# Waits carried by the instructions themselves on four engines of a decoder layer

**Profiler page.** The page is one execution under the profiler, slowest core; times in us unless marked ns, Lnnn a source line. Parts: engine busy times, 40 slices in busy tenths (PEclk is TensorE's granted clock), DMA queues, the critical chain, the costliest instruction groups (busy, mean ns, idle before and its releaser), DMA issues.

```text
span 281.6 us, 8739 instructions; the slowest of 8 cores (279.9 to 281.6 us)
## 1 busy us (share of the span) xinstructions
PE 259.8 (92%) x2747; PEld 150.7 (54%) x2747; DVE 224.1 (80%) x466; ACT 202.6 (72%) x312; POOL 116.8 (41%) x199
## 2 busy tenths in 40 slices
PE   7799987989899899999999999999999899989994
PEld 3656444433334435544344363354432789989993
DVE  1789575599679999888998988989876386798885
ACT  3477744857468578888989868789999577886730
POOL 8048253525105712201002877658885056321332
PEclk9799999999799999999999999999999999999999
DMA  6924240042502688300000222303110040004001
GB/s 137 315 96 115 66 90 0 3 107 53 129 3 58 104 172 167 84 2 2 2 2 2 74 78 81 111 2 107 47 40 0 17 136 3 0 2 152 3 0 40
DMA packets 12779, 18.35 MB, mean 65 GB/s; under 512 B 2992, under 2 KB 6976, under 8 KB 12736
## 3 DMA queue, kind: packets, MB, share of 16 engines
q1 hardware_dynamic: 12592, 17.63, 24.6%
q10 hardware_dynamic: 144, 0.16, 0.3%
HBM read 15.05 MB, written 2.74 MB: 63 GB/s over the span
## 4 chain that ended last, share of the span: by engine, by line
PE 78%; DVE 8%; issue 8%; ACT 3%; POOL 1%; DVEq 1%; POOLq 0%; ACTq 0%
PE ps L693 21%; PE ps L734 13%; PE ps L634 9%; DVE m_raw_c L1199 3%; PE ps L750 3%; PE ps L831 3%; PE ps L823 2%; PE ps L915 2%; PE ps L900 2%; PE ps L917 2%; PE ps L902 2%; PE ps L916 2%; PE ps L901 2%; PE ps L853 2%; PE ps L615 1%
## 5 line engine op out<-in xcount | busy, mean ns | idle before, releaser
L1032 ACT ACTIVATE pt<-ps 128x1024 f32<-128x1024 f32 (+2 forms) x122 | 115.8, 982 | 22.0 <-PE ps L634 9.2
L1199 DVE TENSOR_REDUCE m_raw_c<-ps 128x1 f32<-128x512 f32 x192 | 120.4, 684 | 12.3 <-PE ps L734 10.5
L693 PE MATMUL ps<-pt,vc 128*9 128x256 f32 (+1 forms) x832 | 62.3, 387 | 1.2 <-DVE m_raw_c L1199 0.4
L734 PE MATMUL ps<-kx,qx 64*128 64x512 bf16 x192 | 57.0, 380 | 2.5 <-DVE m_raw_c L1199 0.7
L634 PE MATMUL ps<-qx,kx 64*128 64x256 bf16 (+1 forms) x416 | 45.8, 271 | 1.5 <-ACT pt L1032 0.9
L734 PEld LDWEIGHTS ps<-kx,qx 64*128 64x128 bf16 x192 | 16.4, 93 | 35.5 <-issue 32.8
L1421 POOL TENSOR_TENSOR m_top<-mx,one 128x8 bf16<-128x8 f32 (+1 forms) x18 | 3.6, 200 | 71.3 <-DVE mx L1220 56.5
L634 PEld LDWEIGHTS ps<-qx,kx 64*128 64x128 bf16 (+1 forms) x416 | 19.6, 94 | 19.1 <-issue 15.4
L693 PEld LDWEIGHTS ps<-pt,vc 128*9 128x9 f32 (+1 forms) x832 | 15.6, 89 | 24.2 <-issue 18.8
L961 ACT ACTIVATE ht<-ps,wc 128x256 f32<-128x256 f32 x64 | 25.8, 473 | 2.9 <-PE ps L902 2.3
L1370 POOL TENSOR_TENSOR w_lo<-stage,w_hi 128x512 fp32r<-128x512 f32 x16 | 20.4, 1272 | 2.6 <-DVE m_raw_c L1199 0.4
(11 more groups left out here) (184 smaller groups left out, 447.4 us busy)
## 6 DMA issues: line engine op xcount, KB each, us to landing
stage<-in_w SPq DMA_DIRECT2D x16, 256.0 KB, 2.7
kx<-ck_scr SPq DMA_DIRECT2D x16, 150.1 KB
ck_scr<-k_part SPq DMA_DIRECT2D x18, 128.0 KB, 3.5
comb_rows<-comb_scr SPq DMA_DIRECT2D x8, 256.0 KB, 4.4
kx<-ck_scr SPq DMA_DIRECT2D x16, 100.1 KB
ctx_t<-in_ctx SPq DMA_DIRECT2D x6, 256.0 KB, 6.8
kx<-ck_scr SPq DMA_DIRECT2D x16, 50.0 KB
rows<-in_rows SPq DMA_DIRECT2D x1, 512.0 KB, 7.0
```

The source lines that it names most:

```text
L693: last = mm(o_ps[at:at + VC, q0:S], v[0:r, kt, g * HPG + 2 * j + hd, :], p[0:r, hd, k * nq:(k + 1) * nq], start=(tiles[0] == 0), stop=(kt ...
L734: last = mm(bank(op), qx[b][own, 2 * g + j, qt * P:(qt + 1) * P], kx[b][own, 2 * g + j, c * BANK:(c + 1) * BANK], start=True, stop=True)
L1032: av(pt[k % PT][0:r, :, 0:w], slot_banks(n)[0:r, :, 0:w], ACT.Exp, scale=SCALE).then_inc(exped, 1)
L1199: rmax(raw[:, c:c + 1], bank(op), AX.X).then_inc(emptied(op), 1)
```

**Starting point.**

| | before |
|---|---|
| median of 3 timed runs | 284.05 us (283.37 to 284.2) |
| profiled execution, slowest core | span 281.6 us (the 8 cores: 279.9 to 281.6) |
| instructions, all engines | 8739 |
| TensorE (PE) busy | 259.8 us, 92% of the span |
| VectorE (DVE) busy | 224.1 us, 80% |
| ScalarE (ACT) busy | 202.6 us, 72% |
| GpSimd (POOL) busy | 116.8 us, 41% |
| 100 to 130 us: PE, DVE, ACT busy | 29.29, 27.15, 24.96 us of 30 |
| 270 to 282 us: PE, DVE, ACT busy | 7.24, 7.69, 0.62 us of 12 |

**Task.**

```python
B, S, SE, D, H, FF, E, K = (2, 256, 1601, 128, 16, 512, 8, 2)   # per core; HD = 8
x = _layernorm(x + _attn(x, x, x, ..., True), ln1_g, ln1_b)                  # causal self-attention
x = _layernorm(x + _attn(x, encoder_output, encoder_output, ..., False), ln2_g, ln2_b)
x = _layernorm(x + _moe(x, router_w, router_b, e_w1, e_b1, e_w2, e_b2), ln3_g, ln3_b)

def _attn(q_in, k_in, v_in, ...):
    scores = jnp.einsum('bqhd,bkhd->bhqk', Q, Kp) / jnp.sqrt(jnp.float32(HD))
    a = jax.nn.softmax(scores, axis=-1)                                      # 16 heads of 8 columns
    return jnp.einsum('bhqk,bkhd->bqhd', a, V).reshape(Bq, Sq, Dm) @ wo + bo

def _moe(x, rw, rb, w1, b1, w2, b2):                                         # 8 experts, the best 2 of them weighted
    topw, topi = jax.lax.top_k(jax.nn.softmax(xf @ rw + rb, axis=-1), K)
    h = jax.nn.gelu(jnp.einsum('td,edf->etf', xf, w1) + b1[:, None, :], approximate=False)
    eo = jnp.einsum('etf,efd->etd', h, w2) + b2[:, None, :]
    return jnp.einsum('etd,te->td', eo, combine)
```

**Modification.** A class `Queue` stands between the kernel and an engine. `wait_ge` no longer issues a wait; it keeps the last one asked for, and issues the one kept before it. The next instruction of the engine that is made through the class carries the kept wait itself. A wait for a semaphore value that this engine has waited for before, or for a lower one, is left out. TensorE, ScalarE, VectorE and GpSimd all use it; the DMA queue on SyncE stays as it was.

```diff
+class Queue:
+    def __init__(self, eng):
+        self.eng, self.due, self.seen = eng, None, {}
+    def wait_ge(self, s, n):
+        if self.seen.get(s.name, 0) >= n:
+            return
+        self.seen[s.name] = n
+        if self.due is not None:
+            self.eng.wait_ge(*self.due)
+        self.due = s, n
+    def issues(self, op):
+        def issue(*args, **kwargs):
+            instruction = op(*args, **kwargs)
+            if self.due is not None:
+                instruction._wait_ge(*self.due)
+                self.due = None
+            return instruction
+        return issue
...
         def _(pe):
-            mm, tr = nc.tensor.matmul, nc.tensor.transpose
+            pe = Queue(pe)
+            mm, tr = pe.issues(nc.tensor.matmul), pe.issues(nc.tensor.transpose)
...
-            av, cp = nc.scalar.activation, nc.scalar.copy
             act.dma_start(wc[:, 0:WC_FIRST], a["wc"][:, 0:WC_FIRST]).then_inc(w_first, 16)
+            act = Queue(act)
+            av, cp = act.issues(nc.scalar.activation), act.issues(nc.scalar.copy)
...
-            tt, ts, cp = nc.vector.tensor_tensor, nc.vector.tensor_scalar, nc.vector.tensor_copy
-            stt, rmax = nc.vector.scalar_tensor_tensor, nc.vector.reduce_max
-            nc.vector.memset(zeros[:].bitcast(F32), 0.0).then_inc(zeros_made, 1)
+            dve = Queue(dve)
+            tt, ts, cp = dve.issues(nc.vector.tensor_tensor), dve.issues(nc.vector.tensor_scalar), dve.issues(nc.vector.tensor_copy)
+            stt, rmax, rsum_of = dve.issues(nc.vector.scalar_tensor_tensor), dve.issues(nc.vector.reduce_max), dve.issues(nc.vector.reduce_sum)
...
-            tt, memset = nc.gpsimd.tensor_tensor, nc.gpsimd.memset
+            pool = Queue(pool)
+            tt, memset, iota = pool.issues(nc.gpsimd.tensor_tensor), pool.issues(nc.gpsimd.memset), pool.issues(nc.gpsimd.iota)
```

More of the change, by code:

```diff
@@ L1068, in _ @@
         def _(dve):
-            tt, ts, cp = nc.vector.tensor_tensor, nc.vector.tensor_scalar, nc.vector.tensor_copy
-            stt, rmax = nc.vector.scalar_tensor_tensor, nc.vector.reduce_max
-            nc.vector.memset(zeros[:].bitcast(F32), 0.0).then_inc(zeros_made, 1)
+            dve = Queue(dve)
+            tt, ts, cp = dve.issues(nc.vector.tensor_tensor), dve.issues(nc.vector.tensor_scalar), dve.issues(nc.vector.tensor_copy)
+            stt, rmax, rsum_of = dve.issues(nc.vector.scalar_tensor_tensor), dve.issues(nc.vector.reduce_max), dve.issues(nc.vector.reduce_sum)
+            reduce, recip, memset = dve.issues(nc.vector.tensor_reduce), dve.issues(nc.vector.reciprocal), dve.issues(nc.vector.memset)
+            bn_stats, bn_aggr = dve.issues(nc.vector.bn_stats), dve.issues(nc.vector.bn_aggr)
+            memset(zeros[:].bitcast(F32), 0.0).then_inc(zeros_made, 1)
             def set_up(b):
-                nc.vector.memset(vs[b][:, :, :, HD], 1.0).then_inc(vs_made, 1)
-                nc.vector.memset(vc[b][:, :, :, HD], 1.0).then_inc(vc_made, 1)
+                memset(vs[b][:, :, :, HD], 1.0).then_inc(vs_made, 1)
+                memset(vc[b][:, :, :, HD], 1.0).then_inc(vc_made, 1)
             for b in range(B):
@@ L1148, in stats @@
                 for qt in range(QT):
-                    nc.vector.bn_stats(bst[z][:, b, qt, :], v[:, qt, :]).then_inc(y_stat[z], 1)
+                    bn_stats(bst[z][:, b, qt, :], v[:, qt, :]).then_inc(y_stat[z], 1)
                 dve.wait_ge(y_stat[z], QT * (b + 1))
-                nc.vector.memset(held[:], 0.0)
+                memset(held[:], 0.0)
                 for qt in range(QT):
-                    nc.vector.bn_aggr(mv[z][:, b, qt, :], bst[z][:, b, qt, :]).then_inc(mv_made[z], 1)
+                    bn_aggr(mv[z][:, b, qt, :], bst[z][:, b, qt, :]).then_inc(mv_made[z], 1)
             for op in PLAN:
@@ L1170, in _ @@
                     dve.wait_ge(last4_out, 1)
-                    nc.vector.memset(o_ps, 0.0).then_inc(o_zeroed, 1)
+                    memset(o_ps, 0.0).then_inc(o_zeroed, 1)
                 elif name == "k" and b == 0:
@@ L1230, in _ @@
                     r = rsum[side][:, b, i, :]
-                    nc.vector.reciprocal(r, v[:, :, HD]).then_inc(o_summed, 1)
+                    recip(r, v[:, :, HD]).then_inc(o_summed, 1)
                     dve.wait_ge(o_summed, O_TOK[op[1:]] + 1)
@@ L1268, in _ @@
                         dve.wait_ge(r_exp, 2 * b + 1)
-                        link(nc.vector.reduce_sum, best[:, 0, :], prob, AX.X)
-                        link(nc.vector.reciprocal, best[:, 0, :], best[:, 0, :])
+                        link(rsum_of, best[:, 0, :], prob, AX.X)
+                        link(recip, best[:, 0, :], best[:, 0, :])
                         link(tt, prob, prob, each(best[:, 0, :]), ALU.mult)
@@ L1280, in _ @@
                         k = (i - 4) // 2
-                        link(nc.vector.tensor_reduce, best[:, 2 * k + 1, :], place, AX.X, ALU.min)
+                        link(reduce, best[:, 2 * k + 1, :], place, AX.X, ALU.min)
                         link(tt, r_hot[:, b, k], io, each(best[:, 2 * k + 1, :]), ALU.is_equal)
@@ L1289, in _ @@
                         link(ts, tw[:, 2, :], tw[:, 1, :], 1.0, None, ALU.add)
-                        link(nc.vector.reciprocal, tw[:, 2, :], tw[:, 2, :])
+                        link(recip, tw[:, 2, :], tw[:, 2, :])
                         link(tt, tw[:, 3, :], tw[:, 1, :], tw[:, 2, :], ALU.mult)
@@ L1386, in _ @@
                 elif name == "prepare":
-                    nc.gpsimd.iota(iota8[:], pattern=[[1, E]], base=-E, channel_multiplier=0,
+                    iota(iota8[:], pattern=[[1, E]], base=-E, channel_multiplier=0,
                                    allow_small_or_imprecise_dtypes=True)
```

**Forecast.** TensorE was taken to carry the chain of waits for most of the span, with 78% of it. Some 70 handoffs shortened by 0.06 us each were to take off 4 us, giving 280.0 us, range 276.0 to 284.0.

**Outcome.** The kernel now needs 5.0% less time.

| | before | after |
|---|---|---|
| median of 5 timed runs each | 284.19 us | 270.39 us |
| ratio, 95% interval | | 0.950 (0.947 to 0.954) |
| instructions, all engines | 8739 | 7067 |
| waits standing as instructions: TensorE, VectorE, ScalarE, GpSimd | 868, 567, 429, 211 | 119, 100, 123, 61 |
| instructions that carry a wait: the same order | 0 | 491, 432, 268, 149 |

The account below looks back on a forecast made before the run.

Parts of the forecast that it names:

- The price of one handoff: Closing layer norm: an instruction carrying its last wait takes about 0.06 us out of each handoff whose wait ends last.
- I count 70 as affected: Start, handoffs between maxima and matmuls, routing and end: 70 handoffs shortened by 0.06 us each, 4 us.
- the 8% of "issue": Chain of waits: some 22 us, at 0.1 to 0.13 us per handoff, bounds the handoffs on the chain near 200.
- the stretches that TensorE fills: Most of the 281.6 us: satisfied waits hide behind running matmuls, so removing them is worth close to zero.
- satisfied waits hide: Score-times-value matmuls: second and third groups of eight add 0.43 us each despite own waits, so met waits cost nothing.
- The last two layer norms: End of the kernel: their shortened handoffs give about 0.6 us of the 4 us.
- The way to the other side: TensorE: a carried wait holds the weight load back too; 0.02 us on some 100 matmul groups gives 286 us; slower 0.11.
- the ring of PSUM banks: Three PSUM banks: earlier engines shift the fixed order against them, the other way to a slower kernel; slower 0.11.

**Why the prediction was wrong.**

The prediction took 4 us off (280.0 us, 276 to 284); the kernel took 270.39 us, 13.8 less. The main cause of the 13.8 us: an instruction that carries the wait which ends last starts 0.06 to 0.07 us sooner after its release than one with that wait standing ahead of it, and by an estimate, gain over price, some 200 handoffs on the way to the end were of this kind. What shows the cause is a pair of kernels with nearly the same number of standing waits (1743 and 1739): with each instruction's last wait standing the kernel took 282.38 us, with a wait met long before standing in its place and the last one carried 272.98 us.

- The price of one handoff was right. The prediction took 0.06 us from the last layer norms; over the whole trace it was 0.062 into TensorE (0.104 to 0.042), 0.068 into VectorE, 0.055 to 0.061 into ScalarE and 0.065 into GpSimd.
- The step that failed was the count of handoffs that hold the kernel up, "I count 70 as affected". 13.8 us at 0.065 is about 210; they were not counted one by one. The prediction had bounded the handoffs near 200 by the 8% of "issue" in the chain (time in which an engine waited for nothing that the profile shows) and then took a third of them without a row for it. That the bound lies near 210 is luck, as the last point of this list shows.
- Behind the count stood a second step, the wrong one in mechanism: the stretches that TensorE fills were said to be worth close to zero. Cross-attention gave 7.5 us of 13.2 between two cores at full clock. TensorE was busy for 144.07 of 151 us there, but some 110 of its weight loads started 0.09 to 0.12 us after the release they waited for; 110 times 0.062 is 6.8 us, if every one of them held TensorE up. With TensorE alone changed, the stretch became 5.3 us shorter, with the other three engines alone 2.8. For some 90 of the 110 the matmul before was still on record, so the delay was not idle time.
- That satisfied waits hide was right in the main: three groups of eight score-times-value matmuls in a row have 1.48 us of records before and after, and maxima that follow closely on VectorE stayed 0.598 us apart. With 1336 met waits put in, the kernel lost some 2.3 us, where the prediction expected nothing.
- Carrying and leaving out repeated waits are not equal parts: carrying alone gave 11.8 us, leaving out the repeats alone 1.8 us.
- The last two layer norms were to give about 0.6 us, and did: from their first statistics to the end of VectorE's last instruction they took 5.82 us before and 5.23 after. There VectorE and GpSimd wait for each other at every step, so every handoff lies on the path.
- The way to the other side, a matmul's wait holding its weight load back, did not come true in the time: the wait sits on the weight load, and with TensorE alone changed the kernel took 276.9 us. Nor did earlier engines cost time against the ring of PSUM banks: with VectorE, ScalarE and GpSimd alone changed it took 278.45 us, against 284.1 before.
- "Issue" was a poor measure to count by. It fell from 8% to 2%, but with a met wait put back ahead of each carrying instruction it is 8% again at 272.98 us, since the pieces around a wait record count as issue.

A small part may be the clock. In the profiled run before, every core but core 7 had one or two stretches of 3.4 us at the lower of the two levels (1.2 instead of 2.4 GHz), within the first 14 us or from about 73 us on; after, two of eight cores had one. The four cores that had it in cross-attention took 152.7 to 153.2 us for that part, core 7 151.6. Between cores without it the difference of the whole kernel is 13.2 us.

The Trainium skill, "Perfetto Trace Analysis", tells a mechanism that fits. In "DVE / Act Engine Instruction (TENSOR_ADD, Activation, etc)" an instruction is decoded and pushed into a wait queue, and its wait is served there; in "Sequencer-only Instruction (DRAIN, etc)" the sequencer itself waits, executes and only then decodes what follows. The trace fits it: from release to start 0.13 us with the wait standing and 0.04 with it carried, in the last layer norm. How much of the difference is decoding no run here parts.

**What to carry to other kernels.**

Count handoffs by the time from release to start in the records, not by idle time: in this kernel, whose engines feed each other through few buffers, some 90 in cross-attention lay beneath the record of a running matmul. Let the instruction carry a wait, and let it be the one that ends last (that this choice matters was counted here, not tested by itself); ahead of it, waits met long ago cost some 2 ns each here, a late one about 0.06 to 0.07 us. Leaving out repeated waits was worth about 2 us here, by itself (1.8) and on top of carrying (2.0); why, no run here parts.

**What the runs showed of the hardware.**

- A standing wait has a record of 0.051 us on TensorE and 0.017 to 0.021 us on the other three engines; around a late one the whole handoff was 0.104 us into TensorE, 0.092 into VectorE, about 0.08 into ScalarE and 0.133 into GpSimd. Carried, it was 0.042, 0.024, 0.023 and 0.068.
- A matmul that carries a wait shows it on its weight load: all 491 of TensorE's carried waits were there.
- On VectorE, in the last layer norms, waits standing in a row behind a late one cost about 0.07 us each (0.02 and 0.05), although they are met by then. Met waits put ahead of carried ones cost some 2 ns each on average (1336 of them, 2.3 us).
- Shortening the handoffs of TensorE (7.3 us) and of the other engines (5.7 us) added up to 13.0 of 13.8 us.
